# A graph network kernel of eight layers: one layer unrolled with its indices read in place, and three other stages rewritten

## The diff under test

Four parts. (1) The message stage is written out without a hardware loop; the copies of indices and keys are gone, and the tables are read in place; gathered rows have three buffers instead of two. (2) In the attention stage both `pick` matrices are built on VectorE, one after the other. (3) The switch experts multiply in fp32r with three products (both factors are split into a leading part and a rest, by ScalarE and VectorE) instead of fp32, on 490 of the 512 rows of an expert, in one pipeline across experts. (4) The depth selection no longer compares every gate value with all 3125; it finds the 1561st largest value by eight rounds of bits, each of which counts, over all partitions by a small matmul, how many values reach 15 candidates.

```diff
+def straight(total, phases):
+    for t in range(total + max(lag for lag, _ in phases)):
+        for lag, fn in phases:
+            if 0 <= t - lag < total:
+                fn(t - lag, (t - lag) % 2, (t - lag) // 2)
...
 def edge_sums(...)
-        at = [S.sb(f"at{i}", [EP, GT, 2], i32) for i in range(2)]
-        key = [S.sb(f"key{i}", [EP, GT, 2]) for i in range(2)]
-        got = [[S.sb(f"got{i}{m}", [EP, GT, tw[m]]) for m in range(T)] for i in range(2)]
+        idx, key = K.idx[side], K.fk[side]
+        got = [[S.sb(f"got{i}{m}", [EP, GT, tw[m]]) for m in range(T)] for i in range(3)]
...
                 def gather(g, slot, turn):
-                    hold(K, pool, at_ready, g + 1)
-                    hold(K, pool, taken if kind == MESSAGE else v_ready, g - 1)
+                    await_(pool, taken, g - 2)
...
-                                got[slot][m][:, j, :], None, tables[m],
-                                bass.IndirectOffsetOnAxis(ap=at[slot][:, j, c:c + 1], axis=0)).then_inc(gathered[slot], 16)
-                skewed(pool, G, [(0, gather)])
+                                got[g % 3][m][:, j, :], None, tables[m],
+                                bass.IndirectOffsetOnAxis(ap=idx[:, g * GT + j, c:c + 1], axis=0)).then_inc(gathered[g % 3], 16)
+                straight(G, [(0, gather)])
...
-                def indices_(g, slot, turn):
-                    hold(K, dve, gathered[slot], per_group * turn)
-                    dve.tensor_copy(at[slot][:, :, :], K.idx[side][:, bass.ds(g * GT, GT), :]).then_inc(at_ready, 1)
...
-                    dve.tensor_copy(key[slot][:, :, :], K.fk[side][:, bass.ds(g * GT, GT), :]).then_inc(key_ready, 1)
-                    dve.wait_ge(gathered[slot], per_group * (turn + 1))
+                    dve.wait_ge(gathered[g % 3], per_group * (g // 3 + 1))
...
 def attend(...)                                  # on GpSimd:
-                    pool.wait_ge(tables_in[b % 3], 16 * (W + 1) * (b // 3 + 1))
-                    await_(pool, qx_ready, QT * b)
-                    pool.tensor_scalar(pick[1][:, :], rel[b % 3][:, :], column[:, 1:2], None, ALU.is_equal).then_inc(picked_far, 1)
...
                 def picks(b):
-                    dve.tensor_scalar(pick[0][:, :], rel[b % 3][:, :], column[:, 0:1], None, ALU.is_equal).then_inc(picked, 1)
+                    for h in range(2):
+                        ins = dve.tensor_scalar(pick[h][:, :], rel[b % 3][:, :], column[:, h:h + 1], None, ALU.is_equal)
+                    ins.then_inc(picked, 1)
...
 def switch_experts(...)                          # on TensorE, USED = 490, PRODUCTS = ((0, 0), (1, 0), (0, 1))
-                            ins = pe.matmul(hp[f % 2][:, :], w1[slot][:, k, f * 128:(f + 1) * 128], rowsT[slot][:, k, :], start=(k == 0), stop=(k == 1))
+                    for i, (x, v) in enumerate(PRODUCTS):
+                        for k in range(2):
+                            ins = pe.matmul(hp[g % 2][:, 0:USED], w1[e % 2][x][:, k, f * 128:(f + 1) * 128], rowsT[e % 2][v][:, k, :],
+                                            start=(i == 0 and k == 0), stop=(i == 2 and k == 1))
...
+                    for r, n in PARTS:
+                        for i, (x, v) in enumerate(PRODUCTS):
+                            ins = pe.matmul(y[0:n, r, 0:D], hid[g % 2][x][:, r * 128:r * 128 + n], w2[e % 2][v][:, f, :],
+                                            start=(f == 0 and i == 0), stop=(f == F - 1 and i == 2))
...                                               # on VectorE, for each f
+                        dve.tensor_copy(hid[g % 2][0][:, :], whole[g % 2][:, :]).then_inc(h_led, 1)
+                        dve.tensor_tensor(hid[g % 2][1][:, :], whole[g % 2][:, :], hid[g % 2][0][:, :].bitcast(fp32), ALU.subtract).then_inc(h_split, 1)
+                        if e + 1 < EX and 2 <= f < 6:
+                            rest(e + 1, f - 2)            # weights: a quarter of 1024 columns less its leading part
...
 def depth_layer(...)
-                    for t in range(NT):
-                        link(dve.scalar_tensor_tensor(junk[:, :], row[:, :], w[:, t, 0:1], order[:, NT - 1 - t:NT - 1 - t + N],
-                                                      ALU.is_equal, ALU.mult, accum_out=v[:, 1, t:t + 1]))
...                                               # SHIFTS = (28, 24, 20, 16, 12, 8, 4, 0)
+                    for r, shift in enumerate(SHIFTS):
+                        n = 7 if r == 0 else 15
+                        if r > 0:
+                            link(dve.tensor_tensor(tried[:, 0:n], steps[:, r, 0:n], over(bits[:, 0:1], [P, n]), ALU.bitwise_or))
+                        of = (tried[:, 0:n] if r > 0 else steps[:, 0, 0:n]).bitcast(fp32)
+                        link(dve.tensor_tensor(over_[:, 0:n, :], over(size[:, :].unsqueeze(1), [P, n, NT]), over(of.unsqueeze(2), [P, n, NT]), ALU.is_ge))
+                        dve.reduce_sum(mine[:, 0:n], over_[:, 0:n, :], AX.X).then_inc(counted, 1)
+                        dve.wait_ge(summed, r + 2)        # TensorE sums over the partitions
+                        link(dve.scalar_tensor_tensor(reached[:, 0:n], sums[:, 0:n], c[:, 3:4], K.ones[0:P, 0:n], ALU.is_ge, ALU.mult, accum_out=c[:, 4:5]))
+                        link(dve.tensor_scalar(found[:, :] if r > 0 else bits[:, :], c[:, 4:5], float(1 << shift), None, ALU.mult))
+                        if r > 0:
+                            link(dve.tensor_tensor(bits[:, :], bits[:, :], found[:, :], ALU.bitwise_or))
```

More of the change, by code:

```diff
@@ L1409, in edge_sums @@
         total = S.ps("total", [EP, GT, bank])
-        at_ready, key_ready, row_ready, mask_ready = S.sem("at"), S.sem("key"), S.sem("row"), S.sem("mask")
+        row_ready, mask_ready = S.sem("row"), S.sem("mask")
         taken, v_ready, summed, out_ready = S.sem("taken"), S.sem("v"), S.sem("sum"), S.sem("out")
-        gathered = [S.indirect(f"gat{i}") for i in range(2)]
+        gathered = [S.indirect(f"gat{i}") for i in range(3)]
         stored = [S.sem(f"st{i}") for i in range(2)]
@@ L1555, in norm @@
                 def norm(g, slot, turn):
-                    hold(K, dve, rstd_ready, g + 1)
-                    hold(K, dve, turned, g - 1)
+                    await_(dve, rstd_ready, g + 1)
+                    await_(dve, turned, g - 1)
                     for j in range(GT):
@@ L1563, in mask @@
                 def mask(g, slot, turn):
-                    hold(K, dve, row_ready, g + 1)
-                    hold(K, dve, summed, g - 1)
-                    dve.tensor_tensor(same[slot][:, :, :], keys_row[:, :, 0:EP], over(key[slot][:, :, 0:1], [EP, GT, EP]),
+                    await_(dve, row_ready, g + 1)
+                    await_(dve, summed, g - 1)
+                    dve.tensor_tensor(same[slot][:, :, :], keys_row[:, :, 0:EP], over(key[:, g * GT:(g + 1) * GT, 0:1], [EP, GT, EP]),
                                       ALU.is_equal).then_inc(mask_ready, 1)
[L1569 to L1574, removed]
+                straight(G, [(norm_lag, norm), (mask_lag, mask), (stats_lag, stats), (take_lag, take)])
             @block.scalar
@@ L1578, in silu @@
                 def silu(g, slot, turn):
-                    hold(K, act, norm_ready, g - 1)
+                    await_(act, norm_ready, g - 1)
                     act.wait_ge(pre_ready, g + 1)
@@ L1583, in copy @@
                 def copy(g, slot, turn):
-                    hold(K, act, multiplied, g)
+                    await_(act, multiplied, g)
                     act.wait_ge(turned, g + 1)
@@ L1588, in message @@
                 def message(g, slot, turn):
-                    hold(K, act, summed, g - 1)
+                    await_(act, summed, g - 1)
                     act.wait_ge(multiplied, g + 1)
@@ L1593, in evacuate @@
                 def evacuate(g, slot, turn):
-                    hold(K, act, stored[slot], 16 * turn)
+                    await_(act, stored[slot], 16 * turn)
                     act.wait_ge(summed, g + 1)
@@ L1612, in turn_ @@
                 def turn_(g, slot, turn):
-                    hold(K, pe, norm_ready, g + 1)
-                    hold(K, pe, copied, g)
+                    await_(pe, norm_ready, g + 1)
+                    await_(pe, copied, g)
                     for j in range(GT):
@@ L1620, in multiply @@
                 def multiply(g, slot, turn):
-                    hold(K, pe, copied, g + 1)
-                    hold(K, pe, v_ready, g)
+                    await_(pe, copied, g + 1)
+                    await_(pe, v_ready, g)
                     for j in range(GT):
@@ L1630, in row @@
                 def row(g, slot, turn):
-                    hold(K, pe, key_ready, g + 1)
-                    hold(K, pe, mask_ready, g)
+                    await_(pe, mask_ready, g)
                     for j in range(GT):
-                        ins = pe.matmul(keys_row[:, j, 0:EP], over(key[slot][:, j, 0:1], [EP, EP]), K.ident[:, :], start=True, stop=True)
```

(190 more changed lines are left out.)

139 lines of the change are left out of this document (56 added, 83 removed).

## The program it belongs to

```python
# 1. message layer (N=3125, D=256, E=50000 edges sorted by receiver)
m = silu(layer_norm(silu(h[i] @ W1a + h[j] @ W1b + d2 * w1c + b1)) @ W2 + b2)   # one row for each edge
agg = segment_sum(m, receiver, N);  x = x + mlp([h, agg])
# 3. attention layer: scores of an edge = q[dst] . (k[src] + e @ We), softmax over the edges of dst, sum of v[src]
# 4. switch layer: each node goes to the best of 8 experts, at most ROOM = 489 nodes for each expert
y_e = relu(rows_e @ w1_e + b1_e) @ w2_e + b2_e          # 256 -> 1024 -> 256
# 6. depth layer: gate value w = h @ wr + br; the N // 2 - 1 = 1561 nodes with the largest w
x = x + where(selected, w * mlp(h), 0)                  # and the residual
```

## Baseline

| what | us |
|---|---|
| time, median of 3 (lowest to highest) | 6240.64 (6224.39 to 6245.10) |
| profiled execution: its own time, and its span | 6227.12, 6225.4 |
| message stage, first gather to start of the last evacuation | 572.0 to 1680.4 |
| attention stage, first to last `pick` on GpSimd | 2881.1 to 3649.1 |
| switch experts, first to last hidden product | 4204.8 to 4456.8 |
| depth selection, first store of w to the next stage's first instruction | 5257.28 to 5363.83 |
| 2250 to 2500: PE busy and matmuls (another layer's experts, fp32r, 256 and 320 columns) | 230.04, 1618 matmuls |
| 1000 to 1250 (message): busy PE, DVE, ACT, POOL | 206.91, 204.19, 86.84, 190.36 |
| 3000 to 3500 (attention): busy PE, DVE, ACT, POOL | 421.82, 439.15, 131.98, 407.56 |

### Its profile

The page is one execution under the profiler, slowest core; times in us unless marked ns, Lnnn a source line. Parts: engine busy times, 40 slices in busy tenths (PEclk is TensorE's granted clock), DMA queues, the critical chain, the costliest instruction groups (busy, mean ns, idle before and its releaser), DMA issues. The chain is left out here.

```text
span 6225.4 us, 78632 instructions
## 1 busy us (share of the span) xinstructions
PE 4221.2 (68%) x24706; PEld 3676.0 (59%) x24706; DVE 3773.2 (61%) x8198; ACT 1674.4 (27%) x2189; POOL 3013.0 (48%) x2770
## 2 busy tenths in 40 slices
PE   0125788888636999956888862749658785389865
PEld 0114666666525888855676741746458685378864
DVE  7875888888614544455888864430278686643434
ACT  2212333333312222201222220112136464412211
POOL 0004777777554777305888752637437372320000
PEclk9557999999866999977888975869879896689877
DMA  9303555555412222115777750013212221002100
GB/s 130 5 21 120 176 179 179 180 179 179 145 26 63 62 55 63 34 53 177 238 235 236 249 186 9 14 63 94 68 50 73 61 75 35 14 5 70 57 14 23
DMA packets 544885, 606.13 MB, mean 97 GB/s; under 512 B 257025, under 2 KB 456877, under 8 KB 543214
## 3 DMA queue, kind: packets, MB, share of 16 engines
q1 hardware_dynamic: 400793, 340.34, 20.5%
q0 software_dynamic: 143808, 262.13, 14.2%
HBM read 409.18 MB, written 212.53 MB: 100 GB/s over the span
## 5 line engine op out<-in xcount | busy, mean ns | idle before, releaser
L644 POOL DMA_INDIRECT dense<-copies,cell x784 | 875.5, 1117 | 618.2 <-POOLq L100 369.2
L1452 POOL DMA_INDIRECT m_got<-mB,m_at x392 | 419.5, 1070 | 133.0 <-issue 133.0
L982 POOL DMA_INDIRECT t_trec<-natural,edge x392 | 400.4, 1021 | 153.7 <-issue 119.2
L1452 POOL DMA_INDIRECT m_got<-mA,m_at x392 | 403.1, 1028 | 132.0 <-issue 121.3
L1627 PE MATMUL m_prod<-m_W,m_xT 128*128 128x256 f32 x1568 | 392.6, 393 | 0.0
L1627 PEld LDWEIGHTS m_prod<-m_W,m_xT 128*128 128x128 f32 x1568 | 282.8, 190 | 78.6 <-issue 47.8
L1987 PE MATMUL t_hp<-t_T,t_w1l 128*128 128x320 f32 x1280 | 292.4, 316 | 27.5 <-DVE t_c2b L1920 25.3
L2346 POOL DMA_INDIRECT a_got<-aKV,idx x256 | 263.7, 1030 | 76.7 <-issue 76.4
L1904 DVE CAST t_hidl<-t_hid 128x640 fp32r<-128x640 f32 x160 | 85.2, 533 | 341.5 <-ACT t_hid L2035 338.1
L1581 ACT ACTIVATE m_act<-m_pre 128x1024 f32<-128x1024 f32 x98 | 103.6, 1057 | 671.8 <-DVE m_pre L1519 671.8
L1617 PE MATMUL m_tp<-ident,m_xn 128*128 128x128 f32 x784 | 132.3, 325 | 216.3 <-DVE m_xn L1559 216.0
(11 more groups left out here) (769 smaller groups left out, 13980.6 us busy)
## 6 DMA issues: line engine op xcount, KB each, us to landing
sums<-a_out SPq DMA_DIRECT2D x49, 1088.0 KB
sums<-m_out SPq DMA_DIRECT2D x98, 512.0 KB, 3.7
dense<-m_blank SPq DMA_DIRECT2D x196, 195.3 KB
s_w<-in_L_ffn_w SPq DMA_DIRECT2D x16, 1024.0 KB
g1b_count<-dense SPq DMA_DIRECT2D x75, 183.1 KB
g2b_count<-dense SPq DMA_DIRECT2D x75, 183.1 KB
rec<-t_trec POOLq DMA_DIRECT2D x28, 476.0 KB, 5.8
dense<-copies,cell POOLq DMA_INDIRECT x784, 3.3
```

What stands on the lines that cost most here:

```text
L644: pool.indirect_dma_start(K.dense[k], bass.IndirectOffsetOnAxis(ap=K.cell[k][:, t:t + 1], axis=0), K.copies[:, t:t + 1], None, bounds_chec ...
L982: pool.indirect_dma_start(self.got[slot][:, j, :], None, self.K.natural, bass.IndirectOffsetOnAxis(ap=self.K.edge[:, t:t + 1], axis=0)).th ...
L1452: pool.indirect_dma_start(got[slot][m][:, j, :], None, tables[m], bass.IndirectOffsetOnAxis(ap=at[slot][:, j, c:c + 1], axis=0)).then_inc( ...
```

## Forecast, written ahead of the run

The four changed stages stand one after another behind barriers, bounded by GpSimd, TensorE or VectorE in turn, so savings add: 45 + 32 + 45 + 76 = 198 us, from 6240.6 to 6043 us, range 5970 to 6115.

## Measured

The edit saved 3.4% of the run time.

The changed kernel took 6024.86 us (median of 4 runs, 6017.65 to 6029.96) against 6242.87 us for the kernel before in the same comparison: a ratio of 0.9655, with a 95% interval from 0.9632 to 0.9678, or 218 us less. The profiled execution has a span of 6021.5 us, against 6225.4 us. Its 204 us come from these stages; the marks are first starts of instructions in the two traces.

What follows compares the result with a forecast made beforehand.

Steps and rivals of the forecast that it cites:

- the forecast's 198: Whole kernel: message stage 45, attention 32, switch experts 45 and depth selection 76 us less, 198 us in sum.
- its term: Message stage: gathers fall from 1.38 to 1.32 us each, 784 x 0.06 = 45 us less.
- its slower case: Whole kernel: about 6270 us if splits stall TensorE, attention gains only work, code fetching costs, selection rounds take 10 us; slower 0.03.
- 25 comparisons of 3.48 us: Depth selection: these, behind a 13 us wait, become eight rounds of 2.8 us, 30 us with head and tail: 76 less.
- TensorE gets faster: Switch experts: 18 fp32r products replace a 3.9 us step at 2.6, nearer 3.0 us; 45 us less for the stage.
- GpSimd's 160 scatters: Switch experts: at about 1.35 us each, they hold the stage to some 215 us.
- three buffers don't issue faster: Message stage: GpSimd sets the pace, so a third buffer of gathered rows doesn't speed up issuing; no size given.
- the loop's share of the gaps: Message stage: the loop's and handshake's share of 119.6 us of issue gaps goes, about 0.03 us a gather.
- part of the stretching of gathers: Message stage: part of the gathers' stretching above their usual 0.96 us goes, as an estimate; no separate size.
- a late pick matrix: Attention: VectorE waits 1.8 us a batch for TensorE's products, which need the late `pick`.
- shrinking by 1.4 us a batch: Attention: with both picks ready after 1.5 instead of 2.9 us, VectorE's wait shrinks; net 0.65 us over 49 batches, 32 less.
- GpSimd was full: Attention: GpSimd is full too and gives up 2.87 us a batch; VectorE bounds the stage then.

## Review

### Why the prediction was right in sum, and where its parts were not

The forecast was 6043 us, between 5970 and 6115, and the kernel took 6025 us. The main cause of the gain is stated by two numbers: with the depth selection of before put back the kernel took 6104 us, so 79 us of the 218 are that selection, and the message stage went from 1119.8 to 1047.6 us in the traces, another 72 us. The switch experts gave 43 us and the attention layer 2 us.

That the sum came out 20 us from the forecast's 198 is partly luck: the message stage gave 27 us more than its term and the attention stage 30 us less, and the two errors cancel. Two figures of the forecast are also mis-added, without weight for the result: 784 gathers at 0.06 us are 47 us and not 45, and the terms of its slower case (+64, +37, +10, and a selection of about 88 instead of 106 us) come to about 6334 us and not to 6270.

**Depth selection: right.** The step was that 25 comparisons of 3.48 us, behind a 13 us wait for a broadcast, would become eight rounds of 2.8 us and 30 us in all. A round measured 2.7 us and the stage 26.3 us. Nothing else runs between its barriers, so nothing took the gain back.

**Switch experts: right, with the reason given.** The step was that TensorE gets faster, and that GpSimd's 160 scatters then hold the stage. TensorE's hidden products went from 252 to 188 us, the stage from 384 to 341 us; the last scatter was issued at 4337.4 us, after the last hidden product at 4316.7 us, and VectorE sat idle for 21.6 us. From the first scatter to the last took 226 us, where the forecast had 215 us and the kernel before 211 us. A scatter lasted 1.08 us on the mean instead of 0.98, and VectorE, which now splits the factors, was busy for 128 us of that stretch instead of 7. So the scatters took 15 us longer than before; whether the splits slowed them, no run here shows.

**Message stage: right engine, gain too small, and one step wrong.** The forecast said that GpSimd's gathers set the pace, that three buffers don't issue faster, and that 0.06 us a gather would go, 45 us in all. GpSimd does set the pace. The step that failed is that a third buffer doesn't speed up the issuing. With two buffers and two semaphores for them instead of three, and nothing else changed, the stage was 29 us longer, all of it in six stalls of GpSimd that come every 112 gathers; the kernel before has such stalls too (2.2 to 4.0 us), and the changed kernel has none. These stalls, 15 us in all, were also what the forecast took for the loop's share of the gaps: apart from them a gap was 0.31 us before and 0.30 us after. The copies of indices and keys cost another 29 us (1105.6 against 1076.7 us, both with two buffers and no loop): 10 of them at the start, since the first gather had to wait for VectorE, which first prepares the weights; the forecast had no term for it. The gathers lasted 29 us longer in all, and shorter stalls gave 9 of that back. The loop cost only 14 us (1119.8 against 1105.6 us). 14, 29 and 29 make up the 72 us, in this order of the steps; in another order the shares could differ. That part of the stretching of gathers would go was forecast rightly: gathers of over 1.5 us, all of them beside VectorE's fused multiply and add, number 72 in the kernel before, 63 without the loop, 10 with the copies gone as well, and 12 in the changed kernel. Why the stalls come every 112 gathers, why the third buffer with its semaphore ends them, and why the copies bring gathers and multiply-adds together, no run here shows.

**Attention: wrong.** The step that failed is that VectorE's wait of 1.8 us a batch was for a late pick matrix. GpSimd finished that matrix before it was needed. In this part of the timeline before, the pick ends at 3208.80 us, and the products that use it start at 3211.5 us:

```profile
3200.31 0.41 DVE L2552 TENSOR_TENSOR_SCAN a_den<-a_table,a_ex 64x128 f32<-64x128 f32 x1
...
3200.77 0.27 PE L2427 MATMUL a_back<-ident,a_ex 64*128 64x64 f32 x1 [0.35 <-DVE a_den L2552]
...
3201.10 0.39 PE L2414 MATMUL a_qx<-a_packedl,a_pick 128*128 x1
...
3202.52 0.69 DVE L2548 TENSOR_TENSOR a_got<-a_got,a_qx 128x512 f32<-128x512 f32 x1 [1.81 <-PE a_qx L2414]
...
3205.53 2.08 DVE L2573 TENSOR_TENSOR H<-H,a_weight 128x512 f32<-128x512 f32 x1
3205.94 2.86 POOL L2350 TENSOR_SCALAR a_pick<-a_rel,a_column 128x1024 fp32r<-128x1024 bf16 x1
...
3211.53 0.56 PE L2414 MATMUL a_qx<-a_packedl,a_pick 128*128 x1
```

The wait stood two quarters further on in each batch, as the first four lines show for the batch before: TensorE's program turned back the denominators (`a_back`), which VectorE had only just computed (`a_den`), ahead of the third quarter of the products (`a_qx` at 3201.10 us), and VectorE needed that quarter next and waited 1.81 us. With this one step moved behind the third quarter, the changed kernel took 5953 us, 72 us less, and that wait was gone. So the attention layer was held by a hand-over from VectorE to TensorE and back, and relieving GpSimd could not shorten it: the wait, which the forecast had shrinking by 1.4 us a batch, grew from 1.8 to 2.1 us (55 and 65 us from 3000 to 3500 us). TensorE's granted clock rose with the hand-over moved, from 0.89 to 0.99; how much of the 72 us that gave was not separated.

The lines at 3205.53 and 3205.94 us show what the move did give VectorE, and what the forecast had no term for: its multiplication beside GpSimd's pick took 2.08 us. From 3000 to 3500 us such multiplications had a mean of 1.00 us, and after, without a pick on GpSimd, 0.68 us:

```profile
L2573 DVE TENSOR_TENSOR H<-a_got,a_weight 128x512 f32<-128x512 f32 x80 | 77.0, 1004 | 0.0
```

```profile
L2554 DVE TENSOR_TENSOR H<-a_got,a_weight 128x512 f32<-128x512 f32 x85 | 54.6, 683 | 0.0
```

With four of them in a batch VectorE gained about 1.3 us, more than the second pick costs it (0.75 us). Its wait for the third quarter grew, and a batch still took about 16 us. The Trainium skill, page "SBUF — State Buffer", section "Who interferes with whom", says that VectorE and GpSimd share a pair of ports, and that whichever of two conflicting operations starts first holds it while the other waits. The trace agrees that one of the two is held up, but not that it is the later one: in 28 of the 31 batches from 3000 to 3500 us, as in the lines above, the multiplication began 0.4 us before the pick, and the pick kept its usual 2.87 us.

The claim that GpSimd was full in this stage did hold. With the pick back on GpSimd and the hand-over moved, the kernel took 6013 us, and with the hand-over moved and both matrices on VectorE 5953 us. Two limits stood at nearly the same height: from the first pick to the last a batch took 15.95 us in the changed kernel, where only the hand-over was left, 15.7 us with the pick back and the hand-over moved, and 14.25 us with neither. The change took one limit away and met the other. In the 60 us there is also that VectorE's own pick lasted 1.90 us beside GpSimd's and its computation of scores 1.32 us instead of 0.23; how much of them is GpSimd's fullness and how much this slowing of VectorE was not separated.

### What to carry to other kernels

When a stage is paced by two things at once, a change to one of them shows nothing until the other is gone too; find for each wait which instruction the waiting one needed next, and what that stood behind in its own engine's program order. A buffer (with its semaphore) can pay though no wait is ever attributed to it: compare the idle time ahead of the issues, not only the named waits. Where an engine is given more room, look for the next engine whose share of the stage ends last, as the scatters did in the switch stage.

### What the runs showed of the hardware that had not been expected

- With two buffers of gathered rows, GpSimd's stream of indirect DMAs stalled for 2.2 to 7.1 us at the 114th gather of the stage and every 112 after it, in the middle of a group, in a loop and without one; with three buffers and three semaphores it did not.
- A one-hot comparison on VectorE of 0.75 us had a median of 2.28 us over the stage in the kernel with the pick on GpSimd and the hand-over moved, where it began about 1.1 us after GpSimd's comparison of the same kind, which kept its 2.87 us.
- Gathers on GpSimd, 0.957 us at the median, stretched to 1.8 us beside VectorE's fused multiply and add. In the kernel before all 72 gathers of over 1.5 us ran into it, and none of the 30 that overlapped the sum ahead of it alone took more than 0.96 us. One of the 72:

```profile
1225.29 1.84 POOL L1452 DMA_INDIRECT m_got<-mA,m_at  x1 [0.30 <-issue]
1226.33 1.67 DVE L1519 SCALAR_TENSOR_TENSOR m_pre<-m_wrow,m_key,m_pre 128x256 f32<-128x256 f32 x4
```

- TensorE's granted clock in the attention stage (the mean over its two levels, 1.2 and 2.4 GHz, as a share of the upper one) was 0.89 from 3000 to 3500 us in the changed kernel, where TensorE waits for the denominators for up to 1.8 us in each batch, and 0.99 with the hand-over moved, where it waits 0.4 us at most. With the hand-over moved and a pick on GpSimd it was 0.92, also with at most 0.4 us for the denominators, so this wait alone doesn't account for the clock.
